# Merging the filter transform with the layer norm, and reading w2 as float32, in a long-convolution block

**Profile.** How to read it: one execution, slowest core, us unless ns; L and a number is a source line. 1 busy time by engine, 2 the same in 40 slices (tenths; PEclk the granted TensorE clock), 3 DMA queues, 4 the chain that set the end, 5 groups by cost and what they waited for, 6 DMA issues and landing times. The chain is left out here.

```text
span 6331.2 us, 53031 instructions; the slowest of 8 cores (6281.9 to 6331.2 us)
## 1 busy us (share of the span) xinstructions
PE 3517.8 (56%) x18560; PEld 1810.9 (29%) x18560; DVE 1496.3 (24%) x2920; ACT 334.5 (5%) x655; POOL 507.8 (8%) x940
## 2 busy tenths in 40 slices
PE   3998002999937015613464238485336667665555
PEld 1443002888823002201121013132112222222222
DVE  0111160444430400020100201313003776600111
ACT  0000000222201000000000000000001111100000
POOL 0000110111110001101111110000000000011111
PEclk9999556999968557756677569798669999998888
DMA  8676668111032038756777565444512111112222
GB/s 153 169 177 162 152 215 122 28 47 36 28 59 29 12 86 202 195 124 153 174 198 182 127 141 178 120 153 136 110 30 76 50 48 50 41 56 70 73 72 72
DMA packets 443714, 681.64 MB, mean 108 GB/s; under 512 B 233024, under 2 KB 288320, under 8 KB 413888
## 3 DMA queue, kind: packets, MB, share of 16 engines
q0 software_dynamic: 98272, 330.45, 24.5%
q1 hardware_dynamic: 345184, 347.80, 18.6%
HBM read 612.46 MB, written 172.49 MB: 124 GB/s over the span
## 5 line engine op out<-in xcount | busy, mean ns | idle before, releaser
L810 PE MATMUL ps<-p_kvg,p_tf 128*128 128x512 bf16 x3264 | 798.8, 409 | 652.3 <-DMA p_tf<-tblf_sp 307.3
L810 PEld LDWEIGHTS ps<-p_kvg,p_tf 128*128 128x128 bf16 x3264 | 332.8, 104 | 1118.3 <-issue 798.4
L1099 PE MATMUL ps<-p_w,p_a 128*128 128x512 bf16 x2048 | 478.7, 387 | 297.6 <-DMA p_w<-w_bf 186.9
L527 PE MATMUL ps<-p_xq,p_wk 128*128 128x256 bf16 x3328 | 367.1, 273 | 447.5 <-DMA p_ckb<-ckb 447.2
L1042 PE MATMUL ps<-p_xn,p_w 128*128 128x512 bf16 x2048 | 477.2, 387 | 241.8 <-DVE p_u L1056 209.7
L345 PE MATMUL ps<-p_ssm,p_tf 128*128 128x512 bf16 x2176 | 480.8, 382 | 137.1 <-DMA p_tf<-fwd_cos 87.1
L527 PEld LDWEIGHTS ps<-p_xq,p_wk 128*128 128x128 bf16 x3328 | 326.2, 98 | 486.6 <-issue 448.2
L885 PE MATMUL ps<-p_xr,p_ti 128*128 128x512 bf16 x544 | 154.5, 435 | 379.9 <-DVE p_xi L864 335.7
L527 PE MATMUL ps<-p_xq,p_wv 128*128 128x256 bf16 x3328 | 365.4, 273 | 0.0
L1099 PEld LDWEIGHTS ps<-p_w,p_a 128*128 128x128 bf16 x2048 | 194.2, 99 | 582.1 <-issue 380.9
L1042 PEld LDWEIGHTS ps<-p_xn,p_w 128*128 128x128 bf16 x2048 | 195.0, 99 | 524.1 <-issue 320.6
(11 more groups left out here) (78 smaller groups left out, 2171.9 us busy)
## 6 DMA issues: line engine op xcount, KB each, us to landing
p_tf<-tblf_sp POOLq DMA_DIRECT2D x68, 1024.0 KB, 7.1
p_tf<-tblf_sp SPq DMA_DIRECT2D x68, 1024.0 KB, 6.1
w_bf<-p_wc SPq DMA_DIRECT2D x256, 256.0 KB, 2.6
tblf_sp<-p_tf SPq DMA_DIRECT2D x34, 1024.0 KB, 11.9
p_wc<-w_lay POOLq DMA_DIRECT2D x128, 256.0 KB, 5.8
p_wc<-w2T POOLq DMA_DIRECT2D x128, 256.0 KB, 5.8
p_x<-x_slab POOLq DMA_DIRECT2D x26, 1024.0 KB, 6.9
p_tf<-fwd_cos POOLq DMA_DIRECT2D x17, 1024.0 KB, 10.2
```

Source lines behind the costliest of these rows:

```text
L527: return E.matmul(bank(b)[:, :TT], w[:, hc * D + ec * 128:hc * D + ec * 128 + 128], xq[qpar][:, hc * XSP + qoff:hc * XSP + qoff + TT], sta ...
L810: return E.matmul(bank(b)[:, :GSZ], tf[par][:, pc * 128:(pc + 1) * 128], kvg[kp3][:, pc * GSZ:(pc + 1) * GSZ], start=(pc == g.PC0), stop=( ...
L1099: return E.matmul(bank(tc)[:, :EOSZ], a[:, fc * NOWN + tc * 128: fc * NOWN + tc * 128 + 128], w2c[par][:, :], start=(fc == 0), stop=(fc == ...
```

**Timings so far.**

- time, median of 3 runs: 6494.92 us
- lowest and highest of them: 6338.03 and 6503.52 us
- profiled execution, time: 6332.73 us
- profiled execution, span: 6331.2 us
- TensorE matmul busy: 3517.8 us (56%)
- VectorE / ScalarE busy: 1496.3 / 334.5 us
- DMA, mean over the span: 108 GB/s

**Task.**

```python
xn = (x - mean) / sqrt(var + 1e-5)                      # x: (2, 4096, 2048) float32
q, k, v = xn @ Wq.T + bq, xn @ Wk.T + bk, xn @ Wv.T + bv
q, k = dwconv3(q), dwconv3(k)                           # causal, width 3, per channel
kv = k * v
y = irfft(rfft(kv, n=fft_size) * rfft(ssm_kernel, n=fft_size))[:L]
attn = ((y + kv * D_skip) * q) @ Wo.T + bo
h = xn @ W1.T                                           # 2048 -> 8192
a = gelu(clip(round(h / 0.1), -32768, 32767) * 0.1)
out = x + attn + a @ W2.T                               # 8192 -> 2048
```

**Change tried.**

- `_phase0` is gone; its work is issued inside the loop of `_phase1`. Behind each of the 26 token tiles come two transform jobs and two inverse-table jobs, while there are any (34 of each).
- The evictions of the transform move from VectorE to ScalarE, and its two PSUM banks from 0 and 1 to 6 and 7.
- Only w1 is converted in `_phase3` (128 jobs), one beside each forward job; none beside the inverse jobs.
- `_phase5` reads w2 as float32 with converting loads, all issued by the GpSimd queue.

```diff
-        _phase0(nc, bld, g, env)
         _phase1(nc, bld, g, env)
...
+        kjobs = [(kc, ri) for kc in range(KC) for ri in range(2)]
+        def emit_khat(n):
...
                 v = bld.dma(rec, "gpsimd", gTF[par], tf[par][:, :], tsrc[kc])
                 bld.wait(rec, "sync", gTF[par], v)
                 bld.dma(rec, "sync", xTF[par],
                         env["tblf_sp"][ri, kc], tf[par][:, :])
                 bld.wait(rec, "tensor", gTF[par], v)
                 for gg in range(GR):
-                    bnk = (job * GR + gg) % 2
+                    bnk = 6 + (job * GR + gg) % 2
...
-                    ev = bld.tok(rec, "vector", "V",
+                    ev = bld.tok(rec, "scalar", "A",
                                  lambda E, b=bnk, kpar=kpar:
-                                 E.tensor_copy(kb[kpar][:, :], bank(b)[:, :GSZ]))
+                                 E.copy(kb[kpar][:, :], bank(b)[:, :GSZ]))
...
+        def emit_itab(n):
...
+        KPT = (2 * KC + NTile - 1) // NTile
         for rt in range(NTile):
...
             bld.dma(rec, "sync", xS[par],
                     env["xn_sp"][rt * 128:(rt + 1) * 128, :], xn[par][:, :])
+            emit_khat(KPT)
+            emit_itab(KPT)
+        emit_khat(len(kjobs))
+        emit_itab(len(ijobs))
...
-        for name, dst, rows, cols in (("w1_lay", "w1_bf", g.DFF, D),
-                                      ("w2T", "w2_bf", g.DFF, D)):
+        for name, dst, rows, cols in (("w1_lay", "w1_bf", g.DFF, D),):
...
                                 tf[par][:, :], env["tblf_sp"][ri, kc])
-                    emit_wjobs(2)
+                    emit_wjobs(1)
...
                                 env["tbli_sp"][ri, kc * 128:(kc + 1) * 128, :])
-                    emit_wjobs(2)
...
-    gW2 = [bld.dsem(f"p5gW2{i}", ("gpsimd", "sync")[i % 2]) for i in range(2)]
+    gW2 = [bld.dsem(f"p5gW2{i}", "gpsimd") for i in range(2)]
...
-                weng = ("gpsimd", "sync")[par % 2]
                 if fc >= 2:
-                    bld.wait(rec, weng, "T", w2_tok[(eo, fc - 2)])
+                    bld.wait(rec, "gpsimd", "T", w2_tok[(eo, fc - 2)])
                 elif eo >= 1:
-                    bld.wait(rec, weng, "T", w2_tok[(eo - 1, FCH - 2 + fc)])
-                v = bld.dma(rec, weng, gW2[par], w2c[par][:, :],
-                            env["w2_bf"][fc * 128:(fc + 1) * 128,
-                                         eo * EOSZ:(eo + 1) * EOSZ])
+                    bld.wait(rec, "gpsimd", "T", w2_tok[(eo - 1, FCH - 2 + fc)])
+                v = bld.dma(rec, "gpsimd", gW2[par], w2c[par][:, :],
+                            env["w2T"][fc * 128:(fc + 1) * 128,
+                                       eo * EOSZ:(eo + 1) * EOSZ])
```

More of the change, by code:

```diff
@@ L285, in build_nc, with _phase1 @@
     return nc
-def _phase0(nc, bld, g, env):
+def _phase1(nc, bld, g, env):
     rec = Rec()
     bld.begin_phase()
-    D, F, KC, PCH, SC, GSZ, GR = g.D, g.F, g.KC, g.PCH, g.SC, g.GSZ, g.GR
+    D, ECH, SLABP = g.D, g.ECH, g.SLABP
+    F, KC, PCH, SC, GSZ, GR = g.F, g.KC, g.PCH, g.SC, g.GSZ, g.GR
     bank = env["bank"]
+    NTile = SLABP // 128
+    BCH = min(512, D)
+    NCH = D // BCH
+    gX = [bld.dsem(f"p1gX{i}", "gpsimd") for i in range(2)]
+    xS = [bld.dsem(f"p1xS{i}", "sync") for i in range(2)]
     gB = bld.dsem("p0gB", "gpsimd")
@@ L301, in _phase0 @@
     with ExitStack() as P:
[L302 to L312, removed]
+        sb = lambda name, shape, dt, **kw: P.enter_context(
+            nc.sbuf_tensor(name, list(shape), dt, **kw))
+        xb = [sb(f"p1_x{i}", (128, D), F32) for i in range(2)]
+        xn = [sb(f"p1_xn{i}", (128, D), BF16) for i in range(2)]
+        st6 = sb("p1_st", (128, 6 * NCH), F32)
+        mv = sb("p1_mv", (128, 2), F32)
+        ivs = sb("p1_ivs", (128, 2), F32)
+        ssm_sb = sb("p0_ssm", (128, SC * D), BF16)
+        tf = [sb(f"p0_tf{i}", (128, PCH * 128), BF16) for i in range(2)]
+        tib = [sb(f"p0_ti{i}", (128, g.NOWN), BF16) for i in range(2)]
+        kb = [sb(f"p0_kb{i}", (128, GSZ), BF16) for i in range(2)]
+        zt = sb("p0_zero", (128, D), BF16)
+        bld.dma(rec, "gpsimd", gB,
+                ssm_sb.rearrange("p (sc d) -> p sc d", sc=SC),
+                env["ssmT"].rearrange("(sc sp) d -> sp sc d", sp=128))
+        bld.wait(rec, "tensor", gB, bld.c[gB])
         zv = bld.tok(rec, "vector", "V", lambda E: E.memset(zt[:, :], 0.0))
@@ L322, in _phase0 @@
                         zt[:, :c1 - c0], slow=True)
[L324 to L329, removed]
+        kjobs = [(kc, ri) for kc in range(KC) for ri in range(2)]
+        kstate = {"job": 0, "mm_last": {}, "ev_prev": {}}
+        def emit_khat(n):
+            for _ in range(n):
+                if not kjobs:
+                    return
+                kc, ri = kjobs.pop(0)
+                job = kstate["job"]
+                tsrc = env["fwd_cos"] if ri == 0 else env["fwd_sin"]
                 par = job % 2
@@ L332, in _phase0 @@
                     bld.wait(rec, "gpsimd", xTF[par], bld.c[xTF[par]])
-                    bld.wait(rec, "gpsimd", "T", mm_last[job - 2])
-                v = bld.dma(rec, "gpsimd", gTF[par], tf[par][:, :], src[kc])
+                    bld.wait(rec, "gpsimd", "T", kstate["mm_last"][job - 2])
+                v = bld.dma(rec, "gpsimd", gTF[par], tf[par][:, :], tsrc[kc])
                 bld.wait(rec, "sync", gTF[par], v)
@@ L339, in _phase0 @@
                 for gg in range(GR):
-                    bnk = (job * GR + gg) % 2
+                    bnk = 6 + (job * GR + gg) % 2
                     if job * GR + gg >= 2:
-                        bld.wait(rec, "tensor", "V", ev_prev[(job * GR + gg) - 2])
+                        bld.wait(rec, "tensor", "A",
+                                 kstate["ev_prev"][(job * GR + gg) - 2])
                     def p0mm(E, b, par, sc, gg):
@@ L356, in _phase0 @@
                                  f(E, b, par, SC - 1, gg))
-                    bld.wait(rec, "vector", "T", mt)
+                    bld.wait(rec, "scalar", "T", mt)
                     kpar = (job * GR + gg) % 2
-                    bld.wait(rec, "vector", xKB[kpar], bld.c[xKB[kpar]])
-                    ev = bld.tok(rec, "vector", "V",
+                    bld.wait(rec, "scalar", xKB[kpar], bld.c[xKB[kpar]])
+                    ev = bld.tok(rec, "scalar", "A",
                                  lambda E, b=bnk, kpar=kpar:
-                                 E.tensor_copy(kb[kpar][:, :], bank(b)[:, :GSZ]))
@@ L363, in _phase0 @@
-                    ev_prev[job * GR + gg] = ev
-                    bld.wait(rec, "sync", "V", ev)
+                                 E.copy(kb[kpar][:, :], bank(b)[:, :GSZ]))
+                    kstate["ev_prev"][job * GR + gg] = ev
+                    bld.wait(rec, "sync", "A", ev)
                     bld.dma(rec, "sync", xKB[kpar],
                             env["khat_sp"][ri, kc, gg], kb[kpar][:, :])
-                mm_last = mm_last if job else {}
-                mm_last[job] = bld.c["T"]
@@ L369, in _phase0 @@
[L369 to L402, removed]
+                kstate["mm_last"][job] = bld.c["T"]
@@ new lines, in emit_khat @@
+                kstate["job"] = job + 1
+        ijobs = list(range(2 * KC))
+        def emit_itab(n):
+            for _ in range(n):
+                if not ijobs:
+                    return
+                idx = ijobs.pop(0)
+                ri, kc = idx // KC, idx % KC
+                isrc = env["inv_cos"] if ri == 0 else env["inv_sin"]
+                par = idx % 2
+                if idx >= 2:
+                    bld.wait(rec, "gpsimd", xTI[par], bld.c[xTI[par]])
+                v = bld.dma(rec, "gpsimd", gTI[par], tib[par][:, :],
+                            isrc[kc * 128:(kc + 1) * 128, :])
+                bld.wait(rec, "sync", gTI[par], v)
+                bld.dma(rec, "sync", xTI[par],
+                        env["tbli_sp"][ri, kc * 128:(kc + 1) * 128, :],
+                        tib[par][:, :])
```

**After the run.** The kernel now needs 7.2% less time.

The changed kernel takes 5948.48 us (median of 10 runs, 5877.05 to 6089.78) against 6473.09 us before (10 runs, 6338.03 to 6574.12). The ratio is 0.9284, 95% interval 0.9248 to 0.9321. Both medians contain executions in which one die or both ran at a lower clock and took longer; the ratio leaves these out, and the profiled execution, 5893.25 us, is not one of them.

What follows compares the result with a forecast made beforehand. It took the end as set by a chain of stages, each closed before the next, so every stage counts by its own length. 6333 - 200 - 515 + 110 gave about 5730 us, between 5590 and 5920 us.

Steps and rivals of the forecast that it cites:

- the convolution: Convolution stage: fewer conversions, none beside inverse jobs, gain 515 us: about 380 us from inverse stretches, net 135 us from forward.
- the merged opening: Opening: loads, stores and layer norm run beneath the filter transform, most but not all fitting; gain 200 of 317 us.
- the second product: Second feed-forward product: float32 w2 blocks through one queue land in 3.3 instead of 2.5 us; about 110 us lost.
- The inverse stretches of the first two groups: Convolution: two inverse stretches carrying conversions, 279 and 230 us, are emptied of them; gain about 380 us.
- The four forward stretches: Convolution: one conversion per forward job, about 245 us a group; gains 105 us twice, costs 38 us twice, net 135 us.

Runs made afterwards that it cites:

- the opening put back: The changed kernel with filter transform, inverse tables and layer norm again one after the other, evictions on VectorE; 5933.81 us, ratio 0.9357.

**Why the prediction was wrong.**

**The main cause of the gain.** The changed kernel is 7.2% faster (ratio 0.9284) because the conversions of w1 and w2 to bfloat16 no longer stand beside the inverse transforms, and because there are half as many: the convolution stage fell by 523 us, from 2332.8 to 1810.2 us. In the kernel before, each of the two table queues waited for conversions during 230 to 245 us of a 278 us inverse stretch, the inverse tables behind them came late, and TensorE waited 173 us for them. An inverse job has 8 matmuls and 34 of them take 66 us when nothing is in their way, 1.9 us each; it did not cover a conversion, while a forward job of 24 matmuls, some 6 us, covered most of one. With the same 128 conversions of w1 moved back beside the inverse jobs alone, the convolution took 2053 us and the kernel 6139.5 us, ratio 0.9642. So 243 of the 523 us are the place of the conversions that are left, and the other 280 us went with the half that is gone.

**What the prediction said.** It forecast 5730 us, between 5590 and 5920 us: 200 us from the merged opening, 515 us from the convolution, 110 us lost in the second product. The median came out at 5948.48 us. The direction was right, the gain too large: in the traces 439.5 us were won and not 605.

**Right: the convolution.** Forecast -515 us, measured -523 us. The inverse stretches of the first two groups fell by 377 us together (279 + 230 to 67 + 65; forecast about 380 us). The four forward stretches became 242 to 246 us (forecast 245 us), which won 105 and 108 us in the first two groups and lost 36 and 37 us in the last two (forecast 105 and 38 us).

**Right in kind, in part by luck: the second product.** The forecast was 110 us lost, from a time from issue to landing of an estimated 3.3 us instead of 2.5 and two blocks in flight (0.8 us on each of 128 pairs, which is 102 and not 110). The load landed in 3.2 us and the stage lost 129 us in this trace, 118 us with the opening put back (920.8 - 802.3). Of the 129 us, 73 are more waiting for w2 (186.9 to 259.8 us); 49 are TensorE's own matmuls, 528 instead of 479 us at a mean granted clock of 0.86 instead of 0.90, which the forecast did not have. The wait came from two blocks in flight and not from what one queue of converting loads can bring: with four buffers and the same queue TensorE waited 12 us, the stage fell from 931.5 to 611.7 us and the kernel to 5544.32 us, ratio 0.8741.

**The step that failed: the merged opening.** The prediction took the merged stage, in which the filter transform runs together with the layer norm and the copies of the tables, for one bound by its transfers alone. It counted 556 us of them from the DMA shares and gave the merge 200 us. In the trace it brought 74 us, and in time about 46 us (the kernel with the opening apart has the ratio 0.9357). The transfers took not much more than was counted: 0.79 of 710 us and 0.62 of 59 us are 598 us. What set the pace was a wait that the count leaves out. The transform's results leave PSUM, the memory that TensorE writes, by an eviction (a copy) into one of two buffers, and an eviction must wait until the store two before it has landed. In the merged stage these stores share the DMA engines with the layer norm and the inverse tables, and landed in 9.0 instead of 4.5 us at the median; ScalarE, which does the evictions, waited 436 us for them, and TensorE waited 164 us for ScalarE. The transform's stretch grew from 531 to 710 us.

With eight buffers in place of two, and nothing else changed, it took 571 us at a DMA share of 1.00, and the kernel 5729.77 us, ratio 0.9035. The opening was then 849.9 us long, 215 us under the 1065.0 us before, a little more than the 200 us that the prediction had given the merge: not its count of transfers failed, but the wait for the two buffers, which it had put at nothing.

TensorE's granted clock fell too, from 0.99 to 0.88 as the mean of the stretch (1 is its level of 2.4 GHz, 0.5 that of 1.2 GHz), while it stopped 50 times behind evictions, and its matmuls were busy for 543 instead of 481 us. But the clock did not set the pace. On core 4 of the same execution it was 0.77 and the matmuls were busy for 608 us; TensorE there waited 98 us for evictions instead of 164 us, and the transform was no longer:

```profile
92.00:802.00 710.00, 608.45 (x2176) 241.33 (x2176) 80.49 (x137) 83.02 (x153) 42.90 (x82) 0.77 0.77 188
  ACT p_kb L377: 98.0, 34
```

The profile page of the kernel before showed the wait. VectorE, which did the evictions there, sat idle for 293.1 us until these stores had landed, as the end of the first line says:

```profile
L362 DVE CAST p_kb<-ps 128x512 bf16<-128x512 f32 x136 | 94.1, 692 | 521.4 <-DMA khat_sp<-p_kb 293.1
PE ps L345 <- DVE p_kb L362: 49.8, 33, 3.2
khat_sp<-p_kb SPq DMA_DIRECT2D x136, 128.0 KB, 4.5
```

Only 50 us of that reached TensorE then (second line), and the prediction did not ask what would become of it when the same stores, landing in 4.5 us (third line), had to share.

The stores were not late by their place in the SyncE queue. Issued from the ScalarE queue they landed in 9.8 us, ScalarE still waited 459 us for them, and the kernel had the ratio 0.9215, 44 us won, where eight buffers won 158 us. The Trainium skill says in "DMA: Bandwidth & Descriptors", section "Issuing engines are not separate DMA queues", that transfers run on the same 16 DMA engines whichever engine starts them; the 9.1 and 9.8 us from two queues agree with it.

**A smaller step: where the sum began.** It began at the 6333 us of the profiled execution, which is near the fastest of the kernel before, but the time reported is a median over all executions, 6473.09 us before and 5948.48 us after. The profiled execution after, 5893.25 us, lies within the range, although the sum has the mistake about the merge in it: there the width of the range covers it.

**Not a part of the change.** The output projection was 22 us longer in the profile after. On cores 0 and 4 of that same execution it took 145 to 146 us, and 144.6 to 145.8 us on the slowest core of all five experiments; the slowest core of the profile after had a granted clock of 0.76 there, against 0.89 before. Why is not shown.

**What stays open.** With eight buffers the DMA share is 1.00, but the GpSimd queue also waited 339 us until table stores had left their two buffers; which of the two limits the 571 us was not tried. The conversions in the convolution have two buffers as well, and the GpSimd queue's 230 us were waits for them: with more of these buffers they might cost less beside the inverse jobs too, and that was not tried either. Part of the 44 us won by the ScalarE queue has no shown cause.

**What to carry to other kernels.**

Before work is moved beneath a stage that looks only part busy, look at every buffer with two copies in that stage: its round trip (the landing of the transfer included) can grow when the DMA engines are shared, as it did here from 4.5 to 9.0 us, and the idle time that an engine off the critical path shows now can turn into a wait of the one on it. Background transfers that share in-order queues with a stage's own loads belong beside the longest jobs, not the shortest: here the same 128 conversions cost 415 us beside the short ones and some 160 us beside the long ones. And where a wait for a load is the limit although the engines have room, more buffers can be worth more than smaller data: two more w2 buffers won 320 us in a stage that reading float32 instead of bfloat16 had made 129 us longer.

**What the runs showed of the hardware.**

- 128 KB stores landed in 4.5 us at the median in the opening before, 9.1 us in the merged one and 11.1 us with eight buffers (DMA share 1.00, 233 GB/s). More latency went with a shorter stage, 571 instead of 710 us, because more stores were in flight.
- A DMA share of 1.00 is not one rate: the transform with eight buffers moved 233 GB/s at 1.00, and the last 130 us of the opening after the change 148 GB/s at 1.02.
- One queue of converting loads took 931.5 us for the 256 blocks of w2 with two in flight, 3.6 us a block, and 611.7 us with four, 2.4 us a block, although a load then landed in 3.8 instead of 3.2 us.
- In the first feed-forward product the slowest core's granted clock was 0.82 after and 0.97 before, TensorE's matmuls were busy for 548 and 477 us, and the stage took 700 and 699 us. TensorE's idle time that ended with VectorE shrank from 209.7 to 136.2 us instead: the lower clock cost nothing there, because the longer matmuls took up time in which TensorE had waited for VectorE (484 us busy in both).
